# Queries turned once per tile in the projection stage and stored to HBM, instead of turned per key head inside attention

## The edit

Each tile's rotated q (now in `q_rot`) is turned in the projection stage with 4 transposes into one PSUM bank `q_ps`; ACT rounds it out to `q_hi`, DVE subtracts for `q_lo`, and the sync queue stores both to HBM (`q_turned`, 2 x 512 x 2048). `k_ps` goes from two PSUM banks to one to make room. In attention, `q_stack` is filled by four DMA loads of 256 KB for each unit, issued up to two units ahead. The output projection of a block takes four slots of one 128-token tile each instead of two slots of two.

```diff
+def load_q(sp, q_turned, q_stack, q_in, b, g):
+    block = q_stack[g % 2].shape[2]
+    rows = q_turned.rearrange("a (g h d) t -> a g d h t", g=KV_HEADS, d=HEAD)
+    for r in range(4):
+        sp.dma_start(q_stack[g % 2][r * HEAD:(r + 1) * HEAD, :, :].bitcast(F32),
+                     rows[r // 2, g][:, :, b * block:(b + 1) * block]).then_inc(q_in[g % 2], 16)
...
-        LAGS = 4
+        LAGS = 5
...
+                def store_q(t):
+                    sp.wait_ge(q_split, t + 1)
+                    for part, src in enumerate((q_hi, q_lo)):
+                        sp.dma_start(q_out[part, t], src[t % 2][:, :, :].bitcast(F32)).then_inc(q_stored[t % 2], 16)
+                for t in range(2, TILES):
+                    sp.wait_ge(u_made, t - 1)
+                    sp.dma_start(x[t % 2][:, :], x_tile[t]).then_inc(x_landed[t % 2], 16)
+                    if t >= 6:
+                        store_q(t - 6)
+                for t in range(TILES - 6, TILES):
+                    store_q(t)
+                for k in range(2):
+                    sp.wait_ge(q_stored[k], 16 * TILES)
+                for g in range(2):
+                    load_q(sp, q_turned, q_stack, q_in, 0, g)
...
# ACT, last in step t, behind the copy of the keys to k_stack
+                        act.wait_ge(qt_turned, t - 3)
+                        freed(act, q_stored[k], q_freed(t, k))
+                        act.activation(q_hi[k][:, :, :].rearrange("p g c -> p (g c)"), q_ps[:, :],
+                                       ACT.Copy).then_inc(qhi_made, 1)
...
# DVE, in step t behind k_rows of tile t-3 and ahead of by_cos of tile t-2
+                    if has(t, 4):
+                        dve.wait_ge(qhi_made, t - 3)
+                        dve.tensor_tensor(q_lo[k][:, :, :].rearrange("p g c -> p (g c)"), q_ps[:, :],
+                                          q_hi[k][:, :, :].rearrange("p g c -> p (g c)").bitcast(F32),
+                                          ALU.subtract).then_inc(q_split, 1)
...
# PE, last in step t, behind the key transposes of tile t-4
+                        freed(pe, q_split, t - 4)
+                        for g in range(KV_HEADS):
+                            last = pe.transpose(q_ps[:, g * P:(g + 1) * P], q_rot[k][:, g * P:(g + 1) * P],
+                                                ident[:, :])
+                        last.then_inc(qt_turned, 1)
...
# attention
-    Q_AT = (6, 8)
-    OUT_AT = (12, 14)
+    OUT_AT = (11, 13, 15, 17)
...
+                for unit in range(2, BLOCKS * KV_HEADS):
+                    b, g = divmod(unit, KV_HEADS)
+                    sp.wait_ge(qk_done, 2 * STEPS * (unit - 1))
+                    load_q(sp, q_turned, q_stack, q_in, b, g)
...
-            act.activation(out, slots[i % 3][:, :, :].rearrange("p j (h t) -> p j h t", t=P),
-                           ACT.Copy).then_inc(q_stacked, 1)
...
-                    for r in (0, 1):
-                        last = dve.tensor_copy(q_rows[:, :, :, r, :], src)
-                    last.then_inc(qhi_made, 1)
-                    dve.wait_ge(qhi_made, unit + 1)
-                    for r in (2, 3):
-                        last = dve.tensor_tensor(q_rows[:, :, :, r, :], src, q_rows[:, :, :, 0, :].bitcast(F32),
-                                                 ALU.subtract)
-                    last.then_inc(q_rows_made, 1)
...
-                    for j in range(2):
-                        for h in range(GROUP):
-                            last = pe.transpose(slots[slot][:, j, h * P:(h + 1) * P],
-                                                q_rows[:, 2 * c + j, h].rearrange("p r d -> p (r d)").bitcast(F32),
-                                                ident[:, :])
-                    last.then_inc(q_turned, 1)
...
-                        pe.wait_ge(q_stacked, b * (2 * KV_HEADS) + 2 * g + 2)
+                        pe.wait_ge(q_in[g % 2], 64 * (b * (KV_HEADS // 2) + g // 2 + 1))
```

More of the change, by code:

```diff
@@ L37, with build_qkv @@
 B_ROW, C_ROW, DT_ROW = 0, 32, 64
-def build_qkv(nc, new_sem, x_in, w_qkv, rope, ident, ident_in, neg_half, q_all, k_stack, v_all):
+def load_q(sp, q_turned, q_stack, q_in, b, g):
[4 more added lines that the diff above has]
+                     rows[r // 2, g][:, :, b * block:(b + 1) * block]).then_inc(q_in[g % 2], 16)
+def build_qkv(nc, new_sem, x_in, w_qkv, rope, ident, ident_in, neg_half, q_turned, q_stack, q_in, k_stack, v_all):
     T, C = x_in.shape
@@ L54, in build_qkv @@
     x_tile = x_in.rearrange("(t p) c -> t p c", p=P)
+    q_out = q_turned.rearrange("a (g p) (t c) -> a t p g c", p=P, c=P)
     with ExitStack() as ctx:
@@ L86, in build_qkv @@
         k_rows = pair("k_rows", [P, KV_HEADS, 4, HEAD], F32R)
+        q_rot = pair("q_rot", [P, QC])
+        q_hi = pair("q_hi", [P, KV_HEADS, P], F32R)
+        q_lo = pair("q_lo", [P, KV_HEADS, P], F32R)
         def bank(n, cols):
@@ L92, in build_qkv @@
         proj = bank("proj", 1024)
-        k_ps = bank("k_ps", 512)
+        k_ps = ctx.enter_context(nc.psum_tensor("qkv_k_ps", [P, 512], F32))
+        q_ps = ctx.enter_context(nc.psum_tensor("qkv_q_ps", [P, 512], F32))
         w_in = [sem(f"w_in{c}") for c in range(K_TILES)]
@@ L122, in build_qkv @@
         k_stored = sem("k_stored")
-        LAGS = 4
+        qt_turned = sem("qt_turned")
+        qhi_made = sem("qhi_made")
+        q_split = sem("q_split")
+        q_stored = [sem(f"q_stored{k}") for k in range(2)]
+        LAGS = 5
         FIRST, LAST = 3, TILES // 2 - 1
@@ L147, in freed, with q_freed @@
                 engine.wait_ge(signal, count)
+        def q_freed(t, k):
+            return 32 * ((t - 4) // 2) if isinstance(t, int) else 16 * (t - 4 - k)
         def tile_of(tensor, t):
@@ L234, in step @@
                         act.activation(k_stack[:, :, bass.ds((t - 4) * P, P)],
-                                       k_ps[k][:, :].rearrange("p (g s) -> p g s", g=KV_HEADS),
+                                       k_ps[:, :].rearrange("p (g s) -> p g s", g=KV_HEADS),
                                        ACT.Copy).then_inc(k_stored, 1)
+                        act.wait_ge(qt_turned, t - 3)
+                        freed(act, q_stored[k], q_freed(t, k))
+                        act.activation(q_hi[k][:, :, :].rearrange("p g c -> p (g c)"), q_ps[:, :],
+                                       ACT.Copy).then_inc(qhi_made, 1)
                 steps(step)(act)
@@ L269, in step @@
                                           ALU.add)
-                        dve.tensor_tensor(tile_of(q_all, t - 3), by_cos[1 - k][:, 0:QC], by_sin[1 - k][:, 0:QC],
+                        freed(dve, qt_turned, t - 4)
+                        dve.tensor_tensor(q_rot[1 - k][:, :], by_cos[1 - k][:, 0:QC], by_sin[1 - k][:, 0:QC],
                                           ALU.add).then_inc(k_made, 1)
@@ L341, in step @@
                         pe.wait_ge(k_rows_made, t - 3)
-                        freed(pe, k_stored, t - 5)
+                        freed(pe, k_stored, t - 4)
                         for g in range(KV_HEADS):
-                            last = pe.transpose(k_ps[k][:, g * P:(g + 1) * P],
+                            last = pe.transpose(k_ps[:, g * P:(g + 1) * P],
                                                 k_rows[k][:, g].rearrange("p r d -> p (r d)").bitcast(F32),
@@ L347, in step, with build_attention @@
                         last.then_inc(k_turned, 1)
+                        freed(pe, q_split, t - 4)
[3 more added lines that the diff above has]
+                        last.then_inc(qt_turned, 1)
                 steps(step)(pe)
-def build_attention(nc, new_sem, x_in, x_out, w_out, ident, q_all, k_stack, v_all, x_next, neg_half):
+def build_attention(nc, new_sem, x_in, x_out, w_out, q_turned, q_stack, q_in, k_stack, v_all, x_next, neg_half):
     T, C = x_in.shape
@@ L378, in build_attention @@
     y_blk = x_out.rearrange("(b j p) c -> b p j c", p=P, j=J)
-    Q_AT = (6, 8)
-    OUT_AT = (12, 14)
-    WO_AT = (20, 24, 28, 36)
+    OUT_AT = (11, 13, 15, 17)
     uses = []
     for n in range(N):
-        if n % STEPS in Q_AT:
-            uses.append(("q", n // STEPS, Q_AT.index(n % STEPS)))
         if n in OUT_AT:
@@ L405, in build_attention @@
         ones = sb("ones", [P, HEAD])
-        q_rows = sb("q_rows", [P, J, GROUP, 4, HEAD], F32R)
-        q_stack = [sb(f"q_stack{k}", [P, GROUP, BLOCK], F32R) for k in range(2)]
         probs = sb("probs", [P, RING, WIDE])
@@ L437, in build_attention @@
         out_done = sem("out_done")
[L438 to L441, removed]
         wo_in = sem("wo_in")
@@ L471, in released @@
                 engine.wait_ge(exp_done, exps(b, n, k))
-            elif kind == "q":
-                engine.wait_ge(q_stacked, b * (2 * KV_HEADS) + 2 * n + k + 3)
             else:
-                engine.wait_ge(y_made, J * (b - 1) + 2 * k + 2 + PRIME)
+                engine.wait_ge(y_made, J * (b - 1) + k + 1 + PRIME)
         with nc.Block() as block:
```

(68 more changed lines are left out.)

## The program it belongs to

```python
q = rms_norm(jnp.dot(x, q_kernel))      # 16 heads of 32
k = rms_norm(jnp.dot(x, k_kernel))      # 4 key heads of 32
v = jnp.dot(x, v_kernel)
q = (q * qcos + rotate_half(q) * qsin).astype(x.dtype)
k = (k * kcos + rotate_half(k) * ksin).astype(x.dtype)
logits = jnp.einsum('btkgh,bskh->bkgts', q * scale, k)
probs = jax.nn.softmax(logits.astype(jnp.float32), axis=-1)
encoded = jnp.einsum('bkgts,bskh->btkgh', probs, v)
return jnp.dot(encoded.reshape(B, T, N * H), out_kernel)
```

## Where the time went without the edit

| what | value |
| --- | --- |
| time, median of 3 runs | 1989.42 us (1987.59 to 1991.19) |
| the profiled execution, its time / its span | 1986.7 us / 1985.0 us |
| PE busy over the span | 1822.2 us (92%) |
| DVE, ACT, POOL busy | 66%, 51%, 24% |
| last key transposes of the projection stage begin | 112.51 us from the start |
| first logits of attention begin | 122.00 us |
| DMA `at_y`<-`x`, 1024 KB, issue to landing | 5.5 us (median) |

### One profiled run, no edit

The page is one execution under the profiler, slowest core; times in us unless marked ns, Lnnn a source line. Parts: engine busy times, 40 slices in busy tenths (PEclk is TensorE's granted clock), DMA queues, the critical chain, the costliest instruction groups (busy, mean ns, idle before and its releaser), DMA issues. The chain is left out here.

```text
span 1985.0 us, 27776 instructions
## 1 busy us (share of the span) xinstructions
PE 1822.2 (92%) x9420; PEld 1196.6 (60%) x9420; DVE 1315.0 (66%) x1731; ACT 1017.8 (51%) x1369; POOL 468.9 (24%) x338
## 2 busy tenths in 40 slices
PE   6979999999999999799999768989888989799998
PEld 5743334334433443587888546766766767588886
DVE  6868886887788688345334478777778687443443
ACT  4568886886788688232222264354353543352221
POOL 5630000000000000142011246506417236361110
PEclk9989999999999999799999888998998989899999
DMA  2110001000100100331011230010010100331110
GB/s 94 36 43 1 1 2 43 1 1 2 43 1 2 64 1 1 130 109 57 13 63 64 78 109 1 28 37 11 21 32 11 53 0 21 122 112 64 64 43 22
DMA packets 36503, 79.38 MB, mean 40 GB/s; under 512 B 3376, under 2 KB 3504, under 8 KB 36272
## 3 DMA queue, kind: packets, MB, share of 16 engines
q1 hardware_dynamic: 36400, 78.00, 11.6%
HBM read 61.21 MB, written 16.78 MB: 39 GB/s over the span
## 5 line engine op out<-in xcount | busy, mean ns | idle before, releaser
L549 ACT ACTIVATE at_probs<-at_slot 128x1024 f32<-128x1024 f32 x512 | 496.6, 1029 | 128.7 <-PE at_slot L694 125.6
L694 PE MATMUL at_slot<-at_q_stack,k_stack 128*128 128x512 f32 x1024 | 318.5, 425 | 6.1 <-ACT at_probs L549 5.0
L694 PEld LDWEIGHTS at_slot<-at_q_stack,k_stack 128*128 128x128 f32 x1024 | 168.2, 188 | 245.0 <-ACT at_probs L549 184.9
L588 DVE TENSOR_TENSOR at_sums<-at_sums,at_probs 128x2048 f32<-128x2048 f32 x128 | 295.1, 2305 | 16.7 <-ACT at_probs L549 14.6
L1098 PE MATMUL f_gu_ps<-f_u_hi,f_gu_hi 128*128 128x512 f32 x704 | 281.6, 400 | 10.4 <-issue 7.2
L1098 PE MATMUL f_gu_ps<-f_u_lo,f_gu_hi 128*128 128x512 f32 x704 | 281.4, 400 | 0.0
L705 PE MATMUL at_pv<-at_probs,v_all 128*32 128x512 f32 x2048 | 272.7, 605 | 0.1
L588 DVE TENSOR_TENSOR at_sums<-at_probs 128x2048 f32<-128x2048 f32 x64 | 146.8, 2294 | 104.5 <-ACT at_probs L549 104.5
L1026 DVE SCALAR_TENSOR_TENSOR f_h<-f_gu_ps,f_scale,f_act_g 128x512 f32<-128x512 f32 x88 | 66.0, 750 | 215.2 <-ACT f_act_g L967 215.0
L967 ACT ACTIVATE f_act_g<-f_gu_ps,f_scale 128x512 f32<-128x512 f32 x88 | 60.6, 689 | 236.4 <-PE f_gu_ps L1098 236.4
L1098 PEld LDWEIGHTS f_gu_ps<-f_u_hi,f_gu_hi 128*128 128x128 f32 x704 | 134.4, 191 | 44.0 <-issue 9.2
(11 more groups left out here) (228 smaller groups left out, 3252.4 us busy)
## 6 DMA issues: line engine op xcount, KB each, us to landing
f_stage<-w_ffn SPq DMA_DIRECT2D x22, 512.0 KB, 3.8
f_stage<-w_ffn SPq DMA_DIRECT2D x22, 256.0 KB, 4.0
qkv_x<-x SPq DMA_DIRECT2D x16, 256.0 KB, 2.6
at_y<-x SPq DMA_DIRECT2D x4, 1024.0 KB, 5.5
x_next<-x_after_attention SPq DMA_DIRECT2D x4, 1024.0 KB, 7.9
f_y<-x_after_attention SPq DMA_DIRECT2D x4, 1024.0 KB, 5.6
x_next<-x_after_ffn SPq DMA_DIRECT2D x4, 1024.0 KB, 6.8
ss_res<-x_after_ffn SPq DMA_DIRECT2D x16, 256.0 KB, 2.6
```

Source lines behind the costliest of these rows:

```text
L549: act.activation(wide, slots[i % 3][:, :, :].rearrange("p h t -> p (h t)"), ACT.Exp, scale=SCALE).then_inc(exp_done, 1)
L588: dve.tensor_tensor(acc[:, :], first, probs[:, n % RING, :], ALU.add).then_inc(dve_added, 1)
L694: last = pe.matmul(slots[i % 3][:, h, :], k_stack[:, g, s * P:(s + 1) * P], q_stack[g % 2][:, 2 * half + h, :], start=True, stop=True)
```

## On the chip

New time over old: 1.0135, so slower.

The changed kernel takes 2017.51 us (median of 4 runs, 2014.07 to 2018.26) against 1990.31 us before (4 runs): a ratio of 1.0135, 95% interval 1.0118 to 1.0153, so it is slower. The prediction was 2017 us, 1998 to 2042.

The account below looks back on a forecast made before the run. The prediction took attention as bound by PE, and PE as nearly the limit in the projection stage. It summed 40 + 7 + 8 - 27 = 28 us slower, about 2017 us, 8 times in 10 between 1998 and 2042.

Parts of the forecast that it names:

- Attention gains what PE no longer does: Attention, bound by PE: q transposes leave, 0.79 us a set, 30 sets give 24 us; 27 us gained in all.
- the denominators: Attention: the lighter DVE shortens its wait in front of the denominators a little, within 27 us in all.
- PE waits for u, 40 us in 11 steps: Projection stage: q_hi, q_lo, by_cos and u follow PE's step end, 3.6 us in each of 11 steps, 40 us.
- The clock falls behind the wait, 8 us: Projection stage: PE idle over 3 us a step can drop the granted clock to 0.50; 8 us, could be 20.
- The drain and the way through HBM, 7 us: End of projection: drained steps and the last q's store and 1024 KB load through HBM add some 7 us.
- The strongest way to the other side: Projection: q_lo chain mostly hidden, under 1.5 us a step; attention gains full 27 us; near 1983 us; chance of faster 0.05.

Follow-up runs that it names:

- the run that reached 1999.81 us: The changed kernel with DVE's q_lo subtraction taken one step later (tile t-5 instead of t-4), stores of q not moved: 1999.81 us against 2017.51 us.

## Review

### Why the prediction was right, and which terms were off

**Main cause.** The changed kernel is slower because DVE's subtraction for q_lo stands in the wrong place: it waits for ACT's rounding of what PE turns at the very end of its step, and the normed input u, with which PE's next step begins, stands behind it in DVE's list. That turns an overlapped stage into a serial one. Shown: with q_lo taken one step later, and the stores of q moved too so that they don't hold up the loads of x, the kernel took 1978.20 us; with the stores moved alone, 2016.72 us. The place of this one instruction, with the fall of the clock that follows from it, is worth 38.5 us; all transposes, splits, stores and loads are the same in both.

**Attention gains what PE no longer does: right, but new waits took a part back.** The prediction took 24 us for 30 sets of transposes at 0.79 us and 3 us for the denominators, 27 in all. From the first logits to the last exp the gain was 21.7 us. The wait for the inverse did go (5.1 us to none). What was missed is that the output projection had been moved from step 12 to 11, where its last operand isn't ready: PE waited 2.0 us in each of three blocks. With the projection back at step 12, the same stretch took 645.7 us against 673.6 in the kernel before, a gain of 28 us: the predicted 27 was there, and the moved projection had hidden 6 of it. PE's added wait of 2.44 us early in attention, behind the later load of `w_out`, was missed too.

**PE waits for u, 40 us in 11 steps: right mechanism, size too large.** The prediction had DVE's q_lo, by_cos and u follow the end of PE's step one after another, 3.6 us a step. The 11 steps from tile 4 to tile 15 grew by 44.4 us. With filler matmuls in the wait, which keep the clock up and leave the chain as it is, they grew by 30.1. That is 2.7 us a step and not 3.6. A part of the difference is arithmetic: the prediction's own terms, a chain of 3.6 plus 0.45 for the transposes less 0.76 waited already, add up to 3.3, or 36 us in 11 steps, and the sum would have come to 24 us and about 2014 us. Of the rest, 0.55 is u: in the kernel before u takes 1.09 us while GpSimd makes by_sin at the same time; in the changed kernel by_sin is over by then, and u takes 0.54. The prediction took 1.1 from the old row, but the change moved u to a quiet time.

**The clock falls behind the wait, 8 us: right mechanism, size too small.** Behind ten of the eleven idle stretches of 2.65 to 2.83 us PE worked at 0.50 for some 3 us; in the step looked at, the average over 6.1 us of work was 0.72. The filler matmuls gave back 14.3 us in the 11 steps, and 1.6 us more came back in the step behind them. The prediction had 8 and named 20 as possible.

**The drain and the way through HBM, 7 us: right.** From the last u to the first logits it was 7.7 us longer: 5.0 us behind the last key transposes, where q goes to HBM and back, and 2.7 in the drained steps, 1.6 of it the clock. The 1.2 us in the first steps were not predicted and are no fixed cost: the u of tile 4 began at 31.30 us, and in three other runs with q_lo at the same place at 30.08, 30.89 and 33.44. The sum is 44.4 + 7.7 + 1.2 - 21.7 - 0.5 = 31.1 us in the spans; by the medians it is 27.2. That the predicted 28 is so close is luck, for the errors cancel: the wait was put 10 us too high and the clock 6 too low, and the gain of attention was put 5 too high. The wait and the clock together, 48 us predicted and 44.4 measured, were the sounder number.

**The strongest way to the other side** was that q_lo would be hidden and cost under 1.5 us a step, with 1983 us. It didn't happen here, but it is what the kernel does once q_lo and the stores are moved: 6.4 us a step instead of 5.8, and 1978.20 us. So the idea of the change is sound, at 0.56% faster than the kernel before (1988.82 us, measured beside it), and its order of instructions undid it.

**What remains open.** No run has all the repairs at once: q_lo and the stores one step later, the projection back at step 12, the `w_out` load ahead of those of q. Nor was it tried to load the first q straight from SBUF. Why one of the eleven long waits left the clock at 1.00 isn't shown.

### What to carry to other kernels

When work is added to a software pipeline whose engines run in order, ask for each new instruction what it waits for and what stands behind it: one that waits for the end of another engine's step must not stand in front of what that engine's next step begins with. Taking it one iteration later cost no work here; it made the drained steps 3.1 us longer (37.6 against 34.5 us), because the single PSUM bank was then read later. When you move it, follow every queue that waits for its result, the DMA queue too, or the wait only moves, as it did in the run that reached 1999.81 us. And count a wait on TensorE twice if the granted clock falls behind it: here eleven waits of 2.65 to 2.83 us, 30 us in all, cost about 16 us more through the clock.

### What the runs showed of the hardware

- Adding 110 useless matmuls made the kernel 17.2 us faster (2017.51 to 2000.26 us), mostly because the granted clock then stayed at 1.00 in the steps, which is worth 14.3 us in 11 steps and 1.6 in the next. In the changed kernel PE was idle for 2.8 us of a step and then worked at 0.50 from 79.45 us to about 83 us before the rows show 1.00 again. This happened behind ten of its eleven such waits; the step from 60.31 us, behind a wait of 2.75 us, kept 1.00.
- The same DVE instruction (u, 128x512) takes 1.09 us while GpSimd makes by_sin, and 0.54 us when it doesn't. Which of the two starts first matters. In the kernel before by_cos begins at 63.71 us, 0.06 us ahead of by_sin, and takes 0.82 us as it does alone (0.81), while the two by_sin instructions take 2.51 us instead of 1.71. In the kernel with q_lo and the stores moved by_sin begins 0.10 us ahead, and by_cos takes 1.46 us:

```profile
63.77 2.51 POOL L188 TENSOR_TENSOR qkv_by_sin<-qkv_normed,qkv_rope 128x320 f32<-128x320 f32 x2 [1.18 <-ACT qkv_normed L229]
```
```profile
86.37 2.28 POOL L223 TENSOR_TENSOR qkv_by_sin<-qkv_normed,qkv_rope 128x320 f32<-128x320 f32 x2 [1.26 <-ACT qkv_normed L264]
```

  The Trainium skill, "SBUF — State Buffer", "SBUF: two separate sides", says that these two engines share one pair of ports, which, for certain DVE operations, whichever starts first holds for its whole instruction. These rows agree for by_cos: it keeps its time where it starts first, and gets slower where by_sin does. How the two by_sin instructions share the added time isn't shown, as they stand in one row.
- Storing q, 512 KB a tile, did not hold up the loads of x once the queue's order allowed them: with q_lo and the stores one step later, DVE waited for no load of x from 30 to 150 us, where with q_lo alone moved it had waited 18.7 us in 9 waits. A load of x took 2.7 us (median, 40 to 100 us) from issue to landing there, against 2.6 in the kernel before.
